# Key halves by way of a scratch tensor in device memory, in an eight-core attention and mixing kernel

## The chip, the cores and the metric

The kernel runs on all 8 cores of one Trainium2 chip, each with its own share of the queries. The time is the device time of the slowest core, in microseconds (us). Before the change it was 325.06 us, the median of 3 runs (323.99 to 325.91). A core has five engines with instruction streams of their own: PE (TensorE, matmuls and transposes), DVE (VectorE), ACT (ScalarE), POOL (GpSimd) and SP (SyncE, which here does nothing but issue transfers). Transfers run on 16 DMA engines.

## What is computed

The input x is 4096 tokens of 256 numbers. The reference, cut to what matters:

```python
# attention, 16 heads of 16, causal
n = layernorm(x)
q, k, v = n @ wq.T, n @ wk.T, n @ wv.T
scores = q_h @ k_h.T / 4             # per head h; -10000 where key is later than query
x = x + (softmax(scores) @ v_h).merged @ wo.T
# channel mixing over neighbouring tokens
n = layernorm(x)
prev = n shifted by one token
r = sigmoid((mu_r * n + (1 - mu_r) * prev) @ W_r.T)
h = square(relu((mu_k * n + (1 - mu_k) * prev) @ W_k.T))
out = x + r * (h @ W_v.T)
```

## The kernel before, in words

Every core makes keys and values of all 4096 tokens, in 8 chunks of 512, and queries of its own tokens alone. Its queries lie in 8 runs of 63 spread over the sequence and one short "mini" run of 17, worked in 4 ranges (R) of two runs each, and each range in 4 groups (g) of 4 heads: 16 units (R, g), numbered 4R + g.

Scores are wanted at more than 16-bit precision from 16-bit matmuls. So a projected chunk of keys is split into a high half (ScalarE's cast, line 701) and a low half (VectorE's subtraction, line 855), both float16. They lie in `halves`, of which there are three slots (`HSLOTS`), 128 partitions by 2 x 512 numbers for each half: 64 partitions for the even heads (e = 0) and 64 for the odd ones. The score matmul contracts over rows of `keys`: for each e there are three bands of 16 rows (high, high, low, against high, low, high of the queries), then 9 rows that hide later keys, then 2 rows that subtract the row maximum. So each half of a chunk must be moved from 64 partitions to bands of 16 partitions with four heads beside one another. `put_band` (line 464) does this with DMAs within the chip's SBUF, 128 KB each: per chunk, two bands of the high half and one of the low half for each e, six copies. For chunks 6 and 7 (`PACED_CHUNKS`) each copy is a step of its own, "band", which also waits for VectorE's maxima that stand ahead of it in the order (line 547). Queries are placed by the same function.

For each unit, TensorE first computes scores for maxima only (line 1079), VectorE reduces each bank to a row maximum (line 873), GpSimd splits the negated maxima into parts, TensorE turns them, ScalarE copies the turned rows to `max_turned` (line 714, two buffers, `TURNED_SLOTS`), and SP loads them into the last two rows of `queries` ("m_load", line 562). The copy of a unit waits for the load of the unit two earlier to have landed (line 711). Then come the scores (line 985), the exponentials (ScalarE, line 730), the product with the values (line 1150), and for each range the output projection and the mixing.

The order is written out by hand: `ORDER` is a string of letters, one for each step, and each letter takes the next step of its stream (loads, keys, queries, values, maxima, scores, products, tokens; `make_streams`, line 137). Every engine goes through this one plan and does its part of each step, in order; the banks of PSUM are handed out by the plan too. SP issues, all in one queue: the loads of weights and x, the rows that hide keys ("rows_load"), the copies into the bands ("bands", line 531), the loads of maxima, the late weights, and the outputs. A maximum that first reads a chunk waits for its bands (`wait_bands`, line 475), and a slot of `halves` is used again when the copies of the chunk three earlier have landed (`free_halves`, line 457).

Of the kernel before, what the change touches and what calls it, by code (L numbers as in the profile page):

```python
# [27 lines left out]
DK = D // H  # L28
# [108 lines left out]
def make_streams():  # L137

    def normal(which):
        return [("stats", which), ("rstd", which), ("scale", which)]  # L140

    def turned(which):
        return [("xturn", which, c) for c in range(NC)] + ([("xturn_mini",)] if which == "q" else [])

    def projected(which):
        steps = [("project", which, oc) for oc in range(2)] + ([("project_mini",)] if which == "q" else [])
        if which in PACED_CHUNKS:
            return steps + [("band", which, n, e) for n in range(PARTS) for e in range(2)]
        return steps + [("bands", which)]

    def rows(*parts):
        return [("rows_load", which) for which in parts]

    loads = [("w_load", "wk"), ("x_load", 0), ("w_load", "wq"), ("xqp_load",), ("x_load", 1), ("w_load", "wv"), ("x_load", 2)]
    loads += rows("q", 0) + [("x_load", 3)] + rows(1)
    for j in range(4, NT):
        loads += [("x_load", j)] + rows(j - 2)
    loads += rows(NT - 2, NT - 1)
    keys = [("wstat", "wk"), ("stats", 0), ("rstd", 0), ("wscale", "wk"), ("first_scale",), ("wturn", "wk")] + normal(1)
    for j in range(NT):  # L160
        keys += turned(j) + (normal(j + 2) if j + 2 < NT else []) + projected(j)
    queries = [("wstat", "wq"), ("beta",)] + normal("q") + [("wscale", "wq"), ("wturn", "wq")] + turned("q") + projected("q")

    values = [("wstat", "wv"), ("wscale", "wv"), ("wturn", "wv")]
    values += [step for j in range(NT) for step in [("ones", j)] + [("value", j, k) for k in range(TB)]]

    maxima, scores, sums = [], [], []
    for R, g in UNITS:
        maxima += max_steps(R, g) + [("negmax", R, g), ("turn_max", R, g), ("m_load", R, g)]
        for b in range(len(BLOCKS[R])):  # L170
            scores += [(kind, R, g, b, h) for h in range(2) for kind in ("half", "score")]
            sums.append(("pv", R, g, b))
            if b == 0 and R == 0:
                scores.append(("score", R, g, -1, 2))
                sums.append(("mini_pv", g))
        sums.append(("ctx_out", R, g))

    tokens = [("late_load",), ("xq_load", TILES[0])]
    for n, t in enumerate(TILES):
        if t == RANGES - 1:  # L180
            tokens += [("ctx_turn", t, 0, 2), ("back", t, 0, 1), ("ctx_turn", t, 2, 3), ("ctx_turn", t, 3, 4), ("back", t, 1, 2)]
        else:
            tokens += [("ctx_turn", t, 0, GROUPS), ("back", t, 0, NC)]
        tokens += [("xq_load", TILES[n + 1])] if n + 1 < len(TILES) else []
# [6 lines left out]
ORDER = (  # L191
    "lkkkqlklklqlkqllkkkvkqlvkqkkklkvlllkkkvkqvkqkkqvkkkqqkkkkqvvvvklqqlkqkkvvlkkvklkklkvklmmmvvvvvmmmkkv",
    "mkmmkvmmmmkmmkmmkmmkkvmkkvmkmvmmmmkmmmmmkfkkkkkmmmlmmmmmmmmkkvmmssmmmmvvkmfmvmmsssmmmsssspkpmssmmmmp",
    "mpsssvssvmmmmkssmmppmskslmmppssmmkvsssmkssmppmmssssvmmmmkssspmpmssmmssmppmssmmmvssmmvmpssmpkmmmsspmm",
    "mssssfpmfmfsmsmmpssmmsspmsmsfpmmmmfkssssmmppfmmmssvmfffksspmmmkmmsmsfmmssfmssssmmpmmvmmssmfssmpmmmvs",
    "fmspssmmmmmmpfsspfmmmmssssmmppmssmsmmfsmfmmssmmpsmssfmspsmsmmvfsssmsmmpffpmpmmmfssffmmssmssmmfpsmsss",
    "mmpvfmmsskmsspmsmsfmmvmssssmmpmmmmssmppmssmfmmkvfmmmspsmmssmsmksmssmpmsmsmmpssssmlmpmssmssmmpmmsmmms",
    "pmmssmfvsspmmmspsmmssfsmskmmpmmssmpssmssmkmfmffmsmspsmsmmpssssmmpmssmmsspmmsmspmfmssmmmpmmsssspmmmmf",
    "mmssmsspmmssfssmmsmspssmmsfsmssmpmsmsmmppssmmvssmmmpmmmssmpssfssmmssmpmmmsssspmmmmssmmsspmmssmsspmsm",
    "smssmssmpmmssmsspmfmspsmmmsspmmssmsspmmssmssmpmfmssmmpmmsssspmmmsmsmmpssmmmpssmmssssmmmsspmmmspsmssp",  # L200
    "mmsmsfssmmssmpmmmssmfsspssmmmsspssmsmmmsfpmfffpssssffssssssmpppssssfpsssspsspssfsspsssssspsssspfsspf",
    "fpfpfffffffffff",
)


# [16 lines left out]
def attention_mix(nc, a):  # L222
# [50 lines left out]
    with ExitStack() as ctx:  # L273
# [6 lines left out]
        def sem(name):  # L280
            return ctx.enter_context(nc.semaphore(name))
# [152 lines left out]
        maxima_before = {step: sum(s[0] == "max" for s in plan[0:plan.index(step)]) for step in plan if step[0] == "band"}  # L434
# [29 lines left out]
        def put_band(eng, which, band, low, heads=(0, 1)):  # L464

            for e in heads:
                rows, from_rows = slice(64 * e + DK * band, 64 * e + DK * (band + 1)), slice(64 * e, 64 * e + 64)
                if which == "q":
                    to, source = queries[rows], (q_lo if low else q_hi)[from_rows]
                else:  # L470
                    to, source = keys[rows, :, which], (lo if low else hi)[from_rows, which % HSLOTS]
                eng.dma_start(to.rearrange("d q o t -> d q (o t)"), source.rearrange("k o t -> k (o t)"))\  # L472
                    .then_inc((low_placed if low else high_placed)[part_of[which]], 16)

        def wait_bands(eng, which):

            part = part_of[which]
            eng.wait_ge(high_placed[part], 16 * 4)
            eng.wait_ge(low_placed[part], 16 * 2)
            eng.wait_ge(rows_placed[part], 16 * 2)  # L480

        def queries_of(g, x, e, columns):

# [21 lines left out]
        def _(sp):  # L505
            for step in plan:
# [14 lines left out]
                elif kind == "rows_load":  # L521
                    which = step[1]
                    for e in range(2):
                        rows = slice(64 * e + KR, 64 * e + KM)
                        if which == "q":
                            sp.dma_start(queries[rows], a["query_rows"]).then_inc(rows_placed[part_of[which]], 16)
                        else:
                            sp.dma_start(keys[rows, :, which].rearrange("k q o t -> k q (o t)"),
                                         a["key_rows"][:, which].unsqueeze(1).broadcast_to([KM - KR, PAIRS // 2, 2 * T]))\
                                .then_inc(rows_placed[part_of[which]], 16)  # L530
                elif kind == "bands":
                    which = step[1]
                    sp.wait_ge(hi_ready, number["project", which, 1] + 1)
                    if which == "q":
                        sp.wait_ge(hi_mini_ready, 1)
                    for band in (0, 2) if which == "q" else (0, 1):
                        put_band(sp, which, band, False)
                    sp.wait_ge(lo_ready, number["project", which, 1] + 1)
                    if which == "q":
                        sp.wait_ge(lo_mini_ready, 1)  # L540
                    put_band(sp, which, 1 if which == "q" else PARTS - 1, True)
                elif kind == "band":
                    _, which, band, e = step
                    low = band == PARTS - 1
                    sp.wait_ge(lo_ready if low else hi_ready, number["project", which, 1] + 1)

                    sp.wait_ge(max_done, maxima_before[step])
                    put_band(sp, which, band, low, (e,))
# [768 lines left out]
```

## Time and profile before

| | |
|---|---|
| median of 3 runs | 325.06 us |
| the profiled execution | 324.79 us, its span on the slowest core 323.1 us |
| spans of the 8 cores | 320.7 to 323.1 us |
| busy share of the span: PE, DVE, ACT, POOL | 94%, 76%, 67%, 20% |
| DMA, mean over the span | 17.76 MB in 10642 packets, 55 GB/s |
| keys<-halves: copies, KB each, median from issue to landing | 48, 128.0, 4.5 us |
| values<-core_x (loads of x): count, KB each, median to landing | 8, 512.0, 12.9 us |

"Span" is from the first to the last instruction of a core. PE's busy share counts a matmul from its start to a modelled end. DMA share is the mean busy share of a core's 16 DMA engines. "Idle before" in a row is the time for which an engine stood still ahead of an instruction, with what ended it. "SPq" is SP's queue of DMA issues: an entry's time is that of issuing, not that of moving the data.

### The profile page before, as it was taken

How to read it: one execution, taken by the hardware profiler on the slowest of the kernel's cores; microseconds unless marked ns; L12 is line 12 of the kernel's file. 1: busy time of each engine (PE TensorE's matmuls, PEld its weight loads, DVE VectorE, ACT ScalarE, POOL GpSimd, SP SyncE). 2: the span in 40 equal slices, each digit the busy share in tenths (PEclk: the TensorE clock that was granted, in tenths of full speed). 3: DMA queues.
4: the chain of work that ended last, by engine and by line, in shares of the span. 5: the costliest groups of instructions: out<-in, count | busy, mean ns of one | idle time of the engine just before them, and what ended most of it. 6: DMA issues, size and time to landing. Idle time of an engine off the chain costs nothing.

```text
span 323.1 us, 15259 instructions; the slowest of 8 cores (320.7 to 323.1 us)
## 1 busy us (share of the span) xinstructions
PE 303.8 (94%) x6796; PEld 212.7 (66%) x6796; DVE 244.3 (76%) x538; ACT 217.4 (67%) x317; POOL 63.1 (20%) x195
## 2 busy tenths in 40 slices
PE   8799997889999999999999999899999999999985
PEld 8545664555677676766666767667776676678763
DVE  3965444899868779798988989998998998971032
ACT  1334443333587886786778687888979988899932
POOL 5296312343121211102020101110101102020010
PEclk9759999999999999999999999999999999999999
DMA  6956999975723000000000110000000000000000
GB/s 161 297 136 97 142 146 144 184 133 162 113 53 90 6 4 4 4 18 21 19 4 6 36 35 26 21 18 6 21 4 4 20 4 4 2 4 10 17 2 17
DMA packets 10642, 17.76 MB, mean 55 GB/s; under 512 B 2202, under 2 KB 5226, under 8 KB 10554
## 3 DMA queue, kind: packets, MB, share of 16 engines
q1 hardware_dynamic: 10272, 16.63, 25.6%
q8 instruction: 54, 0.88, 1.2%
q0 software_dynamic: 160, 0.08, 0.2%
q14 instruction: 12, 0.10, 0.1%
q10 hardware_dynamic: 144, 0.07, 0.1%
HBM read 9.02 MB, written 0.53 MB: 30 GB/s over the span
## 4 chain that ended last, share of the span: by engine, by line
PE 59%; DVE 19%; ACT 7%; DMA 6%; issue 6%; SPq 2%; POOL 1%; POOLq 0%; DVEq 0%; ACTq 0%
PE ctx_ps L1150 16%; DVE row_max L873 12%; PE banks L1079 10%; PE banks L985 9%; PE banks L1041 8%; ACT probs L730 6%; PE banks L1061 5%; DMA values<-core_x 4%; PE banks L1198 3%; DVE bn L787 2%; DMA early<-core_wq 2%; PE banks L1217 2%; PE banks L1025 1%; SPq L472 1%; PE banks L1092 1%
## 5 line engine op out<-in xcount | busy, mean ns | idle before, releaser
L873 DVE TENSOR_REDUCE row_max<-banks 128x1 f32<-128x512 f32 x288 | 177.8, 681 | 19.3 <-PE banks L1079 12.7
L730 ACT ACTIVATE probs<-banks,pow_out 128x1008 f32<-128x1008 f32 (+3 forms) x164 | 162.2, 1040 | 26.6 <-PE banks L985 25.6
L1150 PE MATMUL ctx_ps<-probs,values 128*32 128x126 f32 (+1 forms) x2656 | 81.7, 264 | 0.5 <-POOL probs L660 0.4
L1079 PE MATMUL banks<-keys,queries 59*64 59x512 f16 (+3 forms) x704 | 77.9, 356 | 3.3 <-issue 2.1
L985 PE MATMUL banks<-queries,keys 59*64 59x126 f16 (+1 forms) x2656 | 69.5, 215 | 2.8 <-ACT probs L730 1.2
L1150 PEld LDWEIGHTS ctx_ps<-probs,values 128*32 128x32 f32 x2656 | 62.8, 109 | 13.4 <-issue 8.8
L985 PEld LDWEIGHTS banks<-queries,keys 59*64 59x64 f16 x2656 | 51.1, 106 | 21.8 <-issue 6.4
L660 POOL TENSOR_SCALAR_AFFINE_SELECT probs<-probs 62x126 f32<-62x126 f32 x64 | 18.7, 293 | 123.8 <-ACT probs L730 123.6
L1079 PEld LDWEIGHTS banks<-keys,queries 59*64 59x64 f16 x704 | 26.7, 105 | 23.5 <-issue 8.7
L1041 PE MATMUL banks<-shared,wkT 128*128 128x512 f32 x64 | 33.4, 660 | 1.5 <-DVE row_max L873 0.8
L1061 PE MATMUL banks<-wvT,shared 128*128 128x256 f32 x128 | 33.4, 392 | 0.0
L701 ACT CAST halves<-banks 128x512 f16<-128x512 f32 x16 | 9.4, 586 | 28.7 <-PE banks L1041 28.6
L1061 PEld LDWEIGHTS banks<-wvT,shared 128*128 128x128 f32 x128 | 22.5, 189 | 6.8 <-issue 3.5
L695 ACT COPY values<-banks 128x256 f32<-128x256 f32 x32 | 12.0, 374 | 16.4 <-PE banks L1061 12.6
L1041 PEld LDWEIGHTS banks<-shared,wkT 128*128 128x128 f32 x64 | 12.4, 207 | 14.1 <-issue 12.4
L855 DVE TENSOR_TENSOR halves<-banks,halves 128x512 f16<-128x512 f32 x16 | 11.0, 689 | 12.9 <-ACT halves L701 12.9
L642 POOL TENSOR_SCALAR neg_max<-neg_max 128x4 f32<-128x4 f32 (+1 forms) x16 | 3.3, 203 | 59.2 <-DVE neg_max L880 59.2
L612 POOL TENSOR_TENSOR rstd<-var_eps,half_minus 128x4 f32<-128x4 f32 (+1 forms) x10 | 9.7, 969 | 22.6 <-DVE var_eps L847 22.6
L625 POOL TENSOR_SCALAR values<-values,rstd 128x256 f32<-128x256 f32 x28 | 13.1, 484 | 0.5
L787 DVE BATCH_NORM_STATS2 bn<-values 128x6 f32<-128x256 f32 x32 | 11.2, 409 | 2.5 <-DMA values<-core_x 2.5
L968 PE MATMUL banks<-eye_big,tri 62*64 62x62 f16 (+1 forms) x144 | 12.0, 188 | 0.0
L888 DVE RECIPROCAL recip<-banks 126x16 f32<-126x16 f32 (+3 forms) x7 | 1.6, 224 | 12.4 <-PE banks L1166 12.2
(120 smaller groups left out, 233.3 us busy)
## 6 DMA issues: line engine op xcount, KB each, us to landing
keys<-halves SPq DMA_DIRECT2D x48, 128.0 KB, 4.5
values<-core_x SPq DMA_DIRECT2D x8, 512.0 KB, 12.9
keys<-core_key_rows SPq DMA_DIRECT2D x16, 88.0 KB
shared<-core_xqp SPq DMA_DIRECT2D x1, 640.0 KB, 9.7
queries<-ctx_sb SPq DMA_DIRECT2D x4, 144.0 KB, 6.5
queries<-max_turned SPq DMA_DIRECT2D x32, 1.0 KB
shared<-core_xq SPq DMA_DIRECT2D x4, 126.0 KB
out<-shared SPq DMA_DIRECT2D x4, 126.0 KB
```

Of the source, the lines that this page charges most:

```text
L625: last = nc.gpsimd.tensor_scalar(src[0:p], src[0:p], rstd[0:p, i:i + 1], 1.0, ALU.mult, ALU.mult)
L660: nc.gpsimd.affine_select(own, own, [[0, 2], [1, RC]], ALU.is_ge, 0.0, base=-1, channel_multiplier=-1)\
L695: nc.scalar.copy(dst, bank[:, 0:D].rearrange("p (h d) -> p h d", d=DK)).then_inc(v_ready, 1)
L730: nc.scalar.activation(probs[:, s % PSLOTS, :, 0:w], banks[:, low:low + 2, 0:w], ACT.Exp, scale=pow_out[:, 5:6]).then_inc(probs_ready, 1)
L787: last = nc.vector.bn_stats(bn[0:p, i], src)
L873: nc.vector.reduce_max(row_max[:, slot, e, n, c:c + 1], bank, AXX).then_inc(max_done, 1)
L968: return nc.tensor.matmul(dst, left, right, start=False, stop=True, tile_position=tile_position)
L985: last = nc.tensor.matmul(banks[head_rows(half, 64), bank_of[score] + e, at:at + TQ - first], keys_of(g, h, e, P * kb + 64 * half, 64), by ...
L1041: last = nc.tensor.matmul(bank, wT[name][:, c, P * oc:P * (oc + 1)], xqT[:, c, 0:QM] if which == "q" else xT[:, which, c], start=(c == 0), ...
L1061: last = nc.tensor.matmul(bank[:, 0:D], xT[:, j, c, P * k:P * (k + 1)], wT["wv"][:, c], start=(c == 0), stop=(c == NC - 1))
L1079: last = nc.tensor.matmul(bank[head_rows(x, 64), at:at + w], queries_of(g, x, e, slice(RS * r, RS * (r + 1))), keys_of(g, x, e, T * c, w), ...
L1150: last = nc.tensor.matmul(ctx_ps[32 * i:32 * i + 32, first:TQ], values[:, v0:v0 + 32], probs[:, slots[x], e, at:at + TQ - first], start=(k ...
```

## The change

The copies of keys within SBUF go. A new tensor `kept` in device memory holds, for every chunk, e and half, 64 rows of 1024 float16. For each chunk, "bands" now issues one store for each half, of all 128 partitions, to `kept[which, :, low]`. A new step, "place", waits for both stores of its chunk and issues four loads, two for each e: one of 32 rows (the high and the low band), one of 16 rows (the high band again). The bands of the keys are now high, low, high, and those of the queries high, high, low; the queries are still copied within SBUF. A slot of `halves` is free when the stores have landed. Chunks 6 and 7 are treated like the others, without waits for maxima. `ORDER` is a new one, so every engine's steps stand in another order in places. In it "place" of chunk 0 comes five steps behind "bands" of chunk 0, with two loads of SP between them; later ones come directly behind, or with one or two of SP's steps between, apart from chunk 7's. The first load of a unit's maxima stands behind "place" of chunk 3, the second behind that of chunk 4, the third behind that of chunk 5, the sixth behind that of chunk 6. The load of x for chunk 4 stands between "bands" and "place" of chunk 0, those of chunks 5 to 7 behind "bands" of chunk 2 and later.

```diff
-PACED_CHUNKS = (6, 7)
...
-        if which in PACED_CHUNKS:
-            return steps + [("band", which, n, e) for n in range(PARTS) for e in range(2)]
         return steps + [("bands", which)]
...
-        keys += turned(j) + (normal(j + 2) if j + 2 < NT else []) + projected(j)
+        keys += turned(j) + (normal(j + 2) if j + 2 < NT else []) + projected(j) + [("place", j)]
...
-    "lkkkqlklklqlkqllkkkvkqlvkqkkklkvlllkkkvkqvkqkkqvkkkqqkkkkqvvvvklqqlkqkkvvlkkvklkklkvklmmmvvvvvmmmkkv",
+    "kkkllqlkqkqlkqqlkvkkklvklqlkkkklvvlkkllqqkkkkkqqvkkkqqvqkqkkkvvkkkvkkkvvlvvlmvkkkmmlmvvmkvkvlkkkkllv",
...
-        high_placed = [sem(f"high_placed{p}") for p in range(len(PARTS_OF_KEYS))]
-        low_placed = [sem(f"low_placed{p}") for p in range(len(PARTS_OF_KEYS))]
+        queries_placed = sem("queries_placed")
+        halves_kept = [sem(f"halves_kept_{j}") for j in range(NT)]
+        keys_placed = [sem(f"keys_placed_{j}") for j in range(NT)]
...
             if which != "q" and which >= HSLOTS:
-                part = part_of[which - HSLOTS]
-                eng.wait_ge(low_placed[part], 16 * 2)
-                eng.wait_ge(high_placed[part], 16 * 4)
+                eng.wait_ge(halves_kept[which - HSLOTS], 16 * 2)
...
+            if which == "q":
+                eng.wait_ge(queries_placed, 16 * 6)
+            else:
+                eng.wait_ge(keys_placed[which], 16 * 4)
+            eng.wait_ge(rows_placed[part_of[which]], 16 * 2)
...
                 elif kind == "bands":
                     which = step[1]
...
+                    for low, source in enumerate((hi, lo)):
+                        sp.wait_ge(lo_ready if low else hi_ready, number["project", which, 1] + 1)
+                        sp.dma_start(a["kept"][which, :, low],
+                                     source[:, which % HSLOTS].rearrange("p o t -> p (o t)")).then_inc(halves_kept[which], 16)
+                elif kind == "place":
+                    which = step[1]
+                    sp.wait_ge(halves_kept[which], 16 * 2)
+                    for e in range(2):
+                        sp.dma_start(keys[64 * e:64 * e + 2 * DK, :, which].rearrange("d q o t -> d q (o t)"),
+                                     a["kept"][which, e].rearrange("h (d q) t -> (h d) q t", q=PAIRS // 2)).then_inc(keys_placed[which], 16)
+                        sp.dma_start(keys[64 * e + 2 * DK:64 * e + 3 * DK, :, which].rearrange("d q o t -> d q (o t)"),
+                                     a["kept"][which, e, 0].rearrange("(d q) t -> d q t", q=PAIRS // 2)).then_inc(keys_placed[which], 16)
...
+    args["kept"] = nc.dram_tensor("kept", (NT, 2, 2, RS, 2 * T), F16, kind="Internal").ap()
```

## Rows read from the trace of the kernel before

**Rows 1.** The page, part 1: busy us, share of the span, instructions.
```profile
PE 303.8 (94%) x6796; PEld 212.7 (66%) x6796; DVE 244.3 (76%) x538; ACT 217.4 (67%) x317; POOL 63.1 (20%) x195
```

**Rows 2.** The page, part 2: busy share of the DMA engines, 40 equal slices.
```profile
DMA  6956999975723000000000110000000000000000
```

**Rows 3.** Stretches: length, busy us (instructions) of each engine, clock, DMA share, GB/s.
```profile
8.00:16.00 8.00, 5.74 (x31) 4.12 (x30) 7.34 (x35) 2.57 (x5) 1.71 (x2) 0.77 0.99 297
...
32.00:40.00 8.00, 8.00 (x35) 5.45 (x34) 3.49 (x13) 3.73 (x9) 2.95 (x6) 1.00 0.96 136
...
48.00:56.00 8.00, 6.29 (x35) 3.98 (x37) 3.27 (x5) 2.32 (x6) 1.99 (x5) 1.00 1.07 140
56.00:64.00 8.00, 7.14 (x69) 4.03 (x63) 6.32 (x18) 2.63 (x6) 2.10 (x7) 1.00 1.02 187
64.00:72.00 8.00, 6.89 (x77) 4.54 (x77) 7.93 (x21) 3.46 (x7) 3.91 (x11) 1.00 0.76 137
```

**Rows 4.** The chain of waits, 44 to 72 us: start, us, what.
```profile
48.43 12.33 DMA values<-core_x
...
62.72 3.67 DVE row_max L873 x6
```

**Rows 5.** SP's queue in order of time: start, us of issuing with waits inside, entries.
```profile
23.58 11.57 SPq L472 DMA_DIRECT2D keys<-halves  x12
...
39.79 2.44 SPq L472 DMA_DIRECT2D queries<-ctx_sb  x4
...
43.54 3.72 SPq L472 DMA_DIRECT2D keys<-halves  x6
...
61.93 0.73 SPq L562 DMA_DIRECT2D queries<-max_turned  x1
...
72.56 0.67 SPq L562 DMA_DIRECT2D queries<-max_turned  x1
...
75.33 0.47 SPq L551 DMA_DIRECT2D late<-core_wo  x1
...
82.90 0.67 SPq L562 DMA_DIRECT2D queries<-max_turned  x1
...
108.42 12.83 SPq L562 DMA_DIRECT2D queries<-max_turned  x4
```

**Rows 6.** DMA in 40 slices, 172.9 to 174.9 us: mini output, 17 rows.
```profile
GB/s 0 0 0 0 0 0 20 20 20 0 0 20 0 41 20 20 20 20 20 41 20 20 20 20 0 0 0 0 0 0 0 0 0 0 0 0 0 0 0 0
DMA packets 18, 0.02 MB, mean 9 GB/s; under 512 B 1, under 2 KB 18, under 8 KB 18
```

**Rows 7.** DMA in 40 slices, 154.4 to 156.4 us: load of 126 rows, 1 KB each.
```profile
GB/s 0 0 20 61 184 143 164 123 82 123 225 246 328 226 287 164 103 41 41 21 0 0 0 0 0 0 0 0 0 0 0 0 0 0 0 0 0 0 0 0
```

**Rows 8.** DMA from 25 to 32 us: the copies of chunk 0.
```profile
DMA packets 467, 0.76 MB, mean 109 GB/s; under 512 B 96, under 2 KB 96, under 8 KB 467
```

**Rows 9.** DMA from 187.2 to 189.2 us: one copy of 128 KB; share of 16 engines.
```profile
DMA packets 83, 0.13 MB, mean 66 GB/s; under 512 B 19, under 2 KB 19, under 8 KB 83
## 3 DMA queue, kind: packets, MB, share of 16 engines
q1 hardware_dynamic: 83, 0.13, 22.0%
```

**Rows 10.** SP's waits (total, times, longest us), and an output's issue in its queue.
```profile
SPq L273 <- DMA out<-shared: 1.6, 1, 1.6
...
230.88 0.35 SPq L568 DMA_DIRECT2D out<-shared  x1
```

**Rows 11.** ScalarE in order of time: its copies of turned maxima, units 2 to 4.
```profile
77.02 0.46 ACT L714 COPY max_turned<-banks 4x384 f16<-4x384 f16 x1
...
83.38 0.47 ACT L714 COPY max_turned<-banks 4x384 f16<-4x384 f16 x1
...
95.60 0.36 ACT L714 COPY max_turned<-banks 4x256 f16<-4x256 f16 x1
```

**Rows 12.** TensorE in order of time: scores, line 985.
```profile
121.58 0.42 PE L985 MATMUL banks<-queries,keys 59*64 59x126 f16 x16
```

**Rows 13.** Stretches of 40 us, columns as in rows 3.
```profile
200.00:240.00 40.00, 38.52 (x1116) 27.43 (x1116) 37.01 (x71) 33.86 (x44) 4.33 (x16) 1.00 0.05 14
```

More of the change, by code:

```diff
@@ L191 @@
 ORDER = (
-    "lkkkqlklklqlkqllkkkvkqlvkqkkklkvlllkkkvkqvkqkkqvkkkqqkkkkqvvvvklqqlkqkkvvlkkvklkklkvklmmmvvvvvmmmkkv",
[L193 to L202, printed above, removed]
+    "kkkllqlkqkqlkqqlkvkkklvklqlkkkklvvlkkllqqkkkkkqqvkkkqqvqkqkkkvvkkkvkkkvvlvvlmvkkkmmlmvvmkvkvlkkkkllv",
+    "kmvkvkmmvmmmmmvkkmmmmkkmmkkkvmkkvvmmkkmmmmmkmmmmkkkkkkmmmmlmmmmmmmkkvmmmssmmssmsmmsmsmmvmsvmsppssfmm",
+    "mpmmmpssvsssmmmsmsppmsmsmmvssmmpspksmkmmssspmfmssmvmmmssppsmmmpsmssmsppmssmmssppkmmssmlkfmmssvmmmssm",
+    "mpmssssfpmmmmfpmmssssfmssmmsmsfpmmpfssmvmkssmmppmmssmfffkvmmmsmsmpmsmsmmfssmmfmssmmmmpsmsfssmpmmvmsm",
+    "spssmmfssvmmmssfpmmmmssfmmfpmsmsmsspmsmsmfmspmsfpssmmpmmssmvfmssmssfpfssmmfmfssmmmfpmmpssmmmsspmfmss",
+    "msvksfmmvssmmpmsmsmmpmsmmspssmsmsfmmmssmmpfssssppmmmmssmmfmmssmmvssmmpssmmssmpmsmmmspssmmsmspmmssmss",
+    "pmmsmfsvmmmmsmsppmssmmssfpssmssmmpmffsfmmspmssmmssmssmpmsmsmsspmlsmsmsksmpmmssmpmfssmmfmmssssmpmmmms",
+    "spmmssfssmmpssmssmmpmsmmmspssmmsspmfssmmvmspsmmsspmmssmmsspmssmmmmpssmmmpssfmssmmmsmspssmmsmspmssmfm",
+    "ssmmsspmssmmsspmmssmsmmmpsmpssmmsspmssmmssmfpmmmsspmmssmsspmmmmssmmpsmmmmspssmssmmsspmmpssssmfmssmms",
+    "smpmmsssspfmmssmpssmmmsspmsmsmsmmmmfssspfmfpfssmfssfssssssppspsssfssspsssspsssffpsssspsspssssssfpfpp",
+    "fpfffffffffff",
 )
@@ L432, in attention_mix @@
                        "attn": x2_ready, "turn2": mix_ready, "up": relu_ready, "gate": tanh_ready, "down": y_ready}
-        maxima_before = {step: sum(s[0] == "max" for s in plan[0:plan.index(step)]) for step in plan if step[0] == "band"}
         mixed_through = {t: sum(step[0] == "turn2" for step in plan[0:plan.index(("mix", t))]) for t in TILES}
@@ L459, in free_halves, with put_query_band @@
             if which != "q" and which >= HSLOTS:
-                part = part_of[which - HSLOTS]
-                eng.wait_ge(low_placed[part], 16 * 2)
-                eng.wait_ge(high_placed[part], 16 * 4)
-        def put_band(eng, which, band, low, heads=(0, 1)):
-            for e in heads:
-                rows, from_rows = slice(64 * e + DK * band, 64 * e + DK * (band + 1)), slice(64 * e, 64 * e + 64)
[L468 to L473, printed above, removed]
-        def wait_bands(eng, which):
[L477 to L480, printed above, removed]
+                eng.wait_ge(halves_kept[which - HSLOTS], 16 * 2)
+        def put_query_band(eng, band, low):
+            for e in range(2):
+                rows, from_rows = slice(64 * e + DK * band, 64 * e + DK * (band + 1)), slice(64 * e, 64 * e + 64)
+                source = (q_lo if low else q_hi)[from_rows]
+                eng.dma_start(queries[rows].rearrange("d q o t -> d q (o t)"), source.rearrange("k o t -> k (o t)"))\
+                    .then_inc(queries_placed, 16)
+        def wait_bands(eng, which):
+            if which == "q":
[3 more added lines that the diff above has]
+            eng.wait_ge(rows_placed[part_of[which]], 16 * 2)
         def queries_of(g, x, e, columns):
@@ L530, in _ @@
                                 .then_inc(rows_placed[part_of[which]], 16)
+                elif kind == "bands" and step[1] == "q":
+                    sp.wait_ge(hi_ready, number["project", "q", 1] + 1)
+                    sp.wait_ge(hi_mini_ready, 1)
+                    for band in (0, 1):
+                        put_query_band(sp, band, False)
+                    sp.wait_ge(lo_ready, number["project", "q", 1] + 1)
+                    sp.wait_ge(lo_mini_ready, 1)
+                    put_query_band(sp, 2, True)
@@ L531, in _ @@
                 elif kind == "bands":
                     which = step[1]
[L533 to L548, printed above, removed]
+                    for low, source in enumerate((hi, lo)):
[5 more added lines that the diff above has]
+                    sp.wait_ge(halves_kept[which], 16 * 2)
+                    for e in range(2):
+                        sp.dma_start(keys[64 * e:64 * e + 2 * DK, :, which].rearrange("d q o t -> d q (o t)"),
+                                     a["kept"][which, e].rearrange("h (d q) t -> (h d) q t", q=PAIRS // 2)).then_inc(keys_placed[which], 16)
+                        sp.dma_start(keys[64 * e + 2 * DK:64 * e + 3 * DK, :, which].rearrange("d q o t -> d q (o t)"),
+                                     a["kept"][which, e, 0].rearrange("(d q) t -> d q t", q=PAIRS // 2)).then_inc(keys_placed[which], 16)
```

## The prediction, made before the changed kernel ran

> **What bounds the kernel now.** I read the page first: TensorE is busy 94% of the span [rows 1], so work put beside it can win little. Then the slices: the DMA engines are busy only in the first third, where the keys are made and spread [rows 2]. Then that third in stretches of 8 us: from 32 to 64 us the DMA share is about 1.0, while TensorE still works 6.3 to 8.0 us of each 8 [rows 3] (of four such stretches the second is left out). From 48 to 72 us it stands for 1.71 + 0.86 + 1.11 = 3.7 us; the chain of waits there passes through a load of 12.33 us and the maxima behind it [rows 4]. That is about all that better key traffic can give back. The view that decides is SP's queue, in order [rows 5]: the key copies, the loads of x, and the loads of the maxima all leave from it, one behind another, and a waiting entry stops them all. No entry of it waits for an earlier transfer today.
>
> **What each chunk does afterwards.** Six copies of 128 KB go. In their place come two stores of 256 KB (SBUF to the scratch tensor), one new wait on SP for both to have landed, and four loads (two of 256 KB, two of 128 KB). Issuing costs the same, 3.72 us for six [rows 5], 0.62 each. The six copies of q stay. What counts is how long the two stores take, because SP stands still for it, eight times.
>
> **How long a store takes.** Its scratch side, `kept[which, :, low]`, is [2, 64, 1024]: the head half e comes first, and the stride between the halves is not the rows' own, so this 2 cannot be folded away. Its chip side is 128 partitions. The trace shows what a leading size does. The store of the mini output, 17 rows of 1 KB, moves at about 20 GB/s, one packet to a slice of 50 ns [rows 6]; a load of 126 rows of the same 1 KB has peaks of 246 to 328 GB/s [rows 7]. A transfer with 128 in front gets 297 GB/s at a DMA share of 0.99 [rows 3], 18.6 for each of 16 engines: the 17 rows had one engine. So I read that a transfer is split evenly by its leading dimension (17 cannot be split evenly over 2 to 16 engines, 126 and 128 can), and that the side with 2 in front lets it use two engines. No transfer of before has 2 in front and a long body, so the bounds are wide. With all 16 engines the 512 KB of a chunk take 1.8 us (297 GB/s) to 4.8 us (109 GB/s, the mean of the copies from 25 to 32 us [rows 8]). With two engines a 2 KB packet costs at most about 0.110 us (share 22.0% of 16 engines over 2 us, 7.04 us, for 64 such packets and 19 small ones [rows 9]), in a copy whose 16 engines write into 16 partitions at once; twice the 0.050 us that 1 KB at 20 GB/s takes is 0.10; without such rivals I take 0.090. Each engine carries 64 packets of each store: 128 x 0.090 = 11.5 us a chunk (9.6 at 0.075, 14.1 at 0.110, and 30 if the crowded 140 GB/s over 16 engines [rows 3] were the rate). Issue, start and receipt add about 2.0 us: 0.35 us of issue and 1.6 us of waiting for the last output [rows 10]. That makes 13.5 us from the first store's issue to the end of the wait.
> The Trainium skill, "DMA: Bandwidth & Descriptors", section "Why a DMA increments its semaphore by 16 and not by 1", says that a DMA gets the largest number of engines up to 16 that divides the slowest dimension of both its sides. By that rule 2 and 128 give two engines, and the trace's 17 rows on one agree.
>
> **The sum.** Times are of the traced execution, which took 324.8 us (span 323.1; the median of the runs is 325.06, 0.3 more). The first halves are ready at 23.6 us [rows 5]; nothing before that changes in kind.
> Chunk 0: 23.6 + 13.5 + 4 x 0.62 = 39.6. From then on the stores stand in the two engines' queues behind the loads just issued for the chunk before: 384 packets on 16 engines, 24 each at 0.11 us, 2.6 us, of which some 2.0 are left. So a chunk costs SP 2.0 + 13.5 + 2.5 = 18.0 us; q's six copies (3.7 us) and some loads fit within the waits.
> Chunk 1 ends at 57.6 and chunk 2 at 75.6. Two row loads and one of x, three issues at about 0.5 us like a late weight's 0.47: 77.1. Chunk 3: 95.1. The load of the first maxima (four issues of about 0.66 us, 2.6; today from 61.93): 97.7. Chunk 4: 115.7, second maxima 118.3 (today from 72.56). Chunk 5: 136.3, third 138.9 (today from 82.90). Then two row loads, the fourth maxima, seven late loads and the fifth maxima (two issues), 1.0 + 2.6 + 3.3 + 1.4: 147.2. Chunk 6: 165.2. A late load and the sixth maxima, 0.5 + 1.4: 167.1, today 108.42 [rows 5].
> What waits for these: ScalarE has two buffers for turned maxima, so its copy for a unit waits until the load of the unit two earlier has landed, and everything behind on ScalarE (all the exponentials) waits with it; then the banks fill and TensorE stands. Today the copies of units 2, 3 and 4 run at 77.02, 83.38 and 95.60 [rows 11]. The copy of unit 4 would wait for the third load, landed at about 140: 44 us late. Unit 5's scores, which by the count of their matmuls start at 121.58 [rows 12], need the sixth load, landed at about 168: 46 us late. The new order has the same steps near these points (the copy of unit 4 after most scores of unit 1). TensorE can do some 3 us of maxima and one pair of scores ahead while it is blocked. Behind unit 5 nothing waits for a store close by: chunk 7's placing stands far behind its stores in the new order, and its cover is all of the work between. TensorE is busy 38.52 us of 40 in the emptiest of the stretches from 120 to 280 us [rows 13], so the delay is not made good: 324.8 + 43 = **368 us**.
> Edits costed at nothing: halves come free sooner (the slot waits for the stores, not the copies), but ScalarE would ask for a slot only after SP has let it; if that cover failed it would add to the same wait. The pacing waits of chunks 6 and 7 on VectorE's maxima go; TensorE covers them today, and what is late next is the load of the maxima, as above. The re-sorted order of the other engines I bound at minus 3.7 us (the holes above) to plus 3 us, and take at zero. A granted clock below full, as the 0.77 of 8 to 16 us [rows 3] where TensorE stood for 2.3 us in 8, may come back while it is blocked; it would add a few us.
>
> **Rivals.**
> *All 16 engines work on the stores, and nothing moves.* For it: if the two sides are matched differently from what I read, 512 KB take 4.8 us + 2.0. The queue then runs: chunk 1 placed at 46 (q's copies leave at 39.79 [rows 5]), chunk 2 at 55.5, chunk 3 at 66.4, first maxima loaded at 69, second 82, third 94. The copies that need them run at 77.02, 83.38 and 95.60: just covered. 322 to 329 us. Against it: the leading 2.
> *It is faster.* Same, at 297 GB/s: a store is 0.9 us, the loads of x no longer queue behind short-armed copies that move about 140 GB/s at a full share, and the 3.7 us of holes go: 321 us. It decides only if the stores cost SP under about 4 us a chunk.
> *Slower, but mildly.* 16 engines, but the 4.2 MB written beside a full DMA share from 32 to 64 us: 4 chunks x 512 KB at 140 GB/s is 15 us more of DMA, some 10 of it on the first maxima: 330 to 342 us.
> *Far slower.* Two engines at the crowded rate, 30 us a chunk: 18.5 more on each of six chunks, about 480 us; against it: while SP waits it issues nothing that could crowd them.
>
> **How the numbers follow.** Two engines as summed 0.75, mild 0.06, far slower 0.04, no change 0.08, faster 0.07. The first case's own range is 345 to 400: 0.075 and 0.110 us a packet change seven chunks by -1.9 and +2.6 us each, that is -13 and +18, and the order and clock do the rest. For 8 in 10 I widen it to 340 to 405, which takes in a part of the mild case. Within 0.5% is what a measurement of this kernel cannot tell from no change; most of the no-change case lies there, the rest of it is slower. Faster 0.07, same 0.07, slower 0.86.
>
> **What would show it.** In SP's queue after the change: the wait in front of a chunk's first load, some 11 to 15 us long each time for the first seven chunks, under 4 us if I am wrong on the engines. In the DMA view: long stretches at about 40 to 50 GB/s and a share near 0.12 while SP waits, against about 1.0 before. First scores not at 83 us but well beyond 100, with idle time of TensorE and VectorE between 60 and 170 us that ends on ScalarE's copy of the maxima. Stores that land 3 to 5 us after their issue, or a first load of maxima issued before 75 us, would sink the forecast; an unchanged queue with a changed time would say that the new order decides.

## The result: 376.4 us, 15.8% slower, and the profile after

The changed kernel takes 376.41 us (median of 4 runs, 375.31 to 377.64) against 325.45 us before on the same chip: ratio 1.158, 95% interval 1.152 to 1.163, or +51 us. The forecast was 368 us, range 340 to 405. The profiled execution took 377.64 us, with a span of 375.8 us on core 4. On the chips used here some executions, of the kernel before too, had some of the cores some per cent longer than the others, at a lower clock; ratios leave these out. Below, a cost in us beside a ratio is (ratio - 1) x 325.

The page of the changed kernel, parts 1 to 3, answering to [rows 1, 2]:

```profile
PE 330.8 (88%) x6796; PEld 230.1 (61%) x6796; DVE 246.2 (66%) x538; ACT 217.8 (58%) x317; POOL 63.4 (17%) x195
...
PE   8799529579966869989999999999899999999995
...
PEclk9699957858875858888888889999899999999999
DMA  6913674564242342430000001005000000000000
```

The instructions are the same in number. TensorE is busy 27 us longer and idle 26 us longer (375.8 - 330.8 = 45.0 against 323.1 - 303.8 = 19.3). The idle slices lie in the first two fifths, and the DMA engines, which were nearly full in the first third before, are mostly at 2 to 7 tenths there: taken together they are not the limit, most of them stand empty. The clock row is below 9 for most of the first 60%.

SP's waits, one line (total, times, longest):

```profile
SPq L542 <- DMA kept<-halves: 63.7, 7, 12.1
```

and the chain of waits, whose first half is made of the same thing:

```profile
23.26 12.05 DMA kept<-halves
...
38.51 13.27 DMA kept<-halves
...
95.63 12.53 DMA kept<-halves
...
114.08 12.58 DMA kept<-halves
```

SP's queue on core 4, answering to [rows 5]; L536 are the stores, L542 the first load of a "place", L464 the copies of queries, L559 the loads of maxima:

```profile
22.15 1.61 SPq L536 DMA_DIRECT2D kept<-halves  x2
...
35.33 0.65 SPq L542 DMA_DIRECT2D keys<-kept  x1
...
39.16 6.39 SPq L464 DMA_DIRECT2D queries<-ctx_sb  x4
...
72.73 1.75 SPq L536 DMA_DIRECT2D kept<-halves  x2
...
89.72 0.59 SPq L542 DMA_DIRECT2D keys<-kept  x1
...
92.27 0.72 SPq L559 DMA_DIRECT2D queries<-max_turned  x1
...
95.07 1.08 SPq L536 DMA_DIRECT2D kept<-halves  x2
108.17 0.59 SPq L542 DMA_DIRECT2D keys<-kept  x1
...
110.72 0.69 SPq L559 DMA_DIRECT2D queries<-max_turned  x1
...
130.54 0.70 SPq L559 DMA_DIRECT2D queries<-max_turned  x1
...
157.90 1.41 SPq L559 DMA_DIRECT2D queries<-max_turned  x2
```

From the stores' issue to the first load is 13.2 us in chunk 0 (22.15 to 35.33) and 13.1 us in chunk 4 (95.07 to 108.17), and as much in chunks 5 and 6; in chunks 1 to 3 it is 13.9, 14.5 and 17.0 us (the last from 72.73 to 89.72). The loads of maxima, today's 61.93, 72.56 and 82.90 [rows 5], leave at 92.27, 110.72 and 130.54. How the stores move is seen in the DMA view from 100 to 102 us, where nothing else runs:

```profile
DMA packets 50, 0.10 MB, mean 51 GB/s; under 512 B 0, under 2 KB 0, under 8 KB 50
## 3 DMA queue, kind: packets, MB, share of 16 engines
q1 hardware_dynamic: 50, 0.10, 13.1%
```

13.1% of 16 engines is 2.1 engines; 2.1 x 2 us over 50 packets is 0.084 us a packet.

ScalarE in order of time, its copies of turned maxima for units 3 and 4, answering to [rows 11]; the brackets are its idle time before and what ended it:

```profile
115.63 0.47 ACT L711 COPY max_turned<-banks 4x384 f16<-4x384 f16 x1 [7.09 <-DMA queries<-max_turned]
...
134.30 0.36 ACT L711 COPY max_turned<-banks 4x256 f16<-4x256 f16 x1 [5.32 <-DMA queries<-max_turned]
```

and TensorE's longest waits:

```profile
PE banks L1076 <- issue: 11.3, 1, 11.3
PE banks L982 <- ACT max_turned L711: 11.1, 2, 6.8
PE banks L1076 <- DMA keys<-kept: 6.4, 1, 6.4
```

Three sorts of lateness show. The 11.3 us end at 54.39 us with the first maximum, and what it lacked was the queries: the keys of chunk 0 had landed by 42.4 us, and of the 96 landing events of the queries' copies, issued from 39.16 us behind the stores of chunk 1, 84 had come by 51.7 us and the last twelve, one after another, from 52.3 to 54.3, once those stores had landed. The 6.4 us are for keys that have not been placed. And the scores (L982) stand for ScalarE, which stands for a load of maxima that has not left SP. Stretches of 8 us on core 4, columns as in [rows 3]:

```profile
96.00:104.00 8.00, 7.69 (x57) 4.28 (x56) 6.39 (x12) 2.58 (x5) 1.55 (x7) 0.81 0.13 42
112.00:120.00 8.00, 3.85 (x63) 2.48 (x64) 2.25 (x4) 3.35 (x5) 0.59 (x2) 0.50 0.29 65
144.00:152.00 8.00, 8.00 (x265) 6.49 (x259) 5.71 (x12) 6.14 (x11) 1.68 (x7) 0.81 0.14 51
200.00:208.00 8.00, 7.96 (x221) 5.70 (x213) 7.65 (x16) 5.50 (x6) 0.84 (x2) 0.81 0.08 21
```

and of core 3 for the last two of them:

```profile
144.00:152.00 8.00, 7.89 (x276) 6.21 (x279) 5.61 (x11) 6.18 (x11) 1.97 (x8) 1.00 0.14 48
...
200.00:208.00 8.00, 7.55 (x221) 5.51 (x218) 7.10 (x18) 6.20 (x11) 1.68 (x5) 1.00 0.02 5
```

While SP waits, the share is 0.13 at 42 GB/s. From 112 to 120 us TensorE stands for more than half the time and the granted clock is 0.50, its lower level (1.2 GHz). Core 3 is back at 1.00, the upper level (2.4 GHz), from 144 us; core 4 stays at 0.81, between the two, past 200 us. Cores 2, 6 and 7 are like core 3; cores 0, 1 and 5 are like core 4.

### The profile page after: what moved, and what is told of

Read it like the earlier page. It is cut to its first block, busy times and chain, and to the rows that moved or that the text cites. A ratio compares the mean times of both kernels' runs of the same rounds, so it can differ in the third digit from the quotient of the medians.

```text
span 375.8 us, 15229 instructions; the slowest of 8 cores (364.0 to 375.8 us)
## 1 busy us (share of the span) xinstructions
PE 330.8 (88%) x6796; PEld 230.1 (61%) x6796; DVE 246.2 (66%) x538; ACT 217.8 (58%) x317; POOL 63.4 (17%) x195
## 4 chain that ended last, share of the span: by engine, by line
PE 45%; DMA 22%; DVE 16%; SPq 8%; issue 4%; ACT 3%; POOL 1%; POOLq 0%; DVEq 0%; ACTq 0%
DMA kept<-halves 18%; PE ctx_ps L1147 15%; DVE row_max L870 9%; PE banks L982 9%; PE banks L1076 9%; DMA values<-core_x 4%; PE banks L1058 3%; PE banks L1195 3%; ACT probs L727 3%; DVE bn L784 2%; SPq L542 2%; SPq L544 2%; PE banks L1214 2%; SPq L521 1%; PE banks L1038 1%
## 5 line engine op out<-in xcount | busy, mean ns | idle before, releaser
L1076 PE MATMUL banks<-keys,queries 59*64 59x512 f16 (+3 forms) x704 | 84.5, 391 | 19.9 <-issue 11.3
L1147 PE MATMUL ctx_ps<-probs,values 128*32 128x126 f32 (+1 forms) x2656 | 87.9, 275 | 2.3 <-issue 2.1
L982 PE MATMUL banks<-queries,keys 59*64 59x126 f16 (+1 forms) x2656 | 79.1, 223 | 12.1 <-ACT max_turned L711 11.1
L982 PEld LDWEIGHTS banks<-queries,keys 59*64 59x64 f16 x2656 | 58.5, 112 | 30.9 <-issue 10.4
L1147 PEld LDWEIGHTS ctx_ps<-probs,values 128*32 128x32 f32 x2656 | 66.8, 114 | 15.3 <-issue 10.8
L1058 PE MATMUL banks<-wvT,shared 128*128 128x256 f32 x128 | 41.2, 462 | 0.0
L1038 PE MATMUL banks<-shared,wkT 128*128 128x512 f32 x64 | 34.9, 687 | 1.3 <-ACT shared L681 0.7
L1058 PEld LDWEIGHTS banks<-wvT,shared 128*128 128x128 f32 x128 | 26.9, 226 | 9.7 <-issue 4.6
L681 ACT COPY shared<-banks 128x512 f32<-128x512 f32 x16 | 9.1, 594 | 13.6 <-PE banks L1022 13.6
L609 POOL TENSOR_TENSOR rstd<-var_eps,half_minus 128x4 f32<-128x4 f32 (+1 forms) x10 | 9.7, 971 | 38.7 <-DVE var_eps L844 36.3
L711 ACT COPY max_turned<-banks 4x256 f16<-4x256 f16 (+1 forms) x16 | 6.2, 385 | 15.0 <-DMA queries<-max_turned 12.4
```

What stands on the lines that cost most here:

```text
L982: last = nc.tensor.matmul(banks[head_rows(half, 64), bank_of[score] + e, at:at + TQ - first], keys_of(g, h, e, P * kb + 64 * half, 64), by ...
L1038: last = nc.tensor.matmul(bank, wT[name][:, c, P * oc:P * (oc + 1)], xqT[:, c, 0:QM] if which == "q" else xT[:, which, c], start=(c == 0), ...
L1058: last = nc.tensor.matmul(bank[:, 0:D], xT[:, j, c, P * k:P * (k + 1)], wT["wv"][:, c], start=(c == 0), stop=(c == NC - 1))
L1076: last = nc.tensor.matmul(bank[head_rows(x, 64), at:at + w], queries_of(g, x, e, slice(RS * r, RS * (r + 1))), keys_of(g, x, e, T * c, w), ...
L1147: last = nc.tensor.matmul(ctx_ps[32 * i:32 * i + 32, first:TQ], values[:, v0:v0 + 32], probs[:, slots[x], e, at:at + TQ - first], start=(k ...
```

## The experiments

**Stores over all engines.** The one suspected part: each store split in two, so that no 2 leads.

```diff
-                        sp.dma_start(a["kept"][which, :, low],
-                                     source[:, which % HSLOTS].rearrange("p o t -> p (o t)")).then_inc(halves_kept[which], 16)
+                        for e in range(2):
+                            sp.dma_start(a["kept"][which, e, low],
+                                         source[64 * e:64 * e + 64, which % HSLOTS].rearrange("p o t -> p (o t)")).then_inc(halves_kept[which], 16)
```

> The changed kernel with each half stored by two transfers, one for each e, of 64 rows on both sides, in place of one with [2, 64] in front; loads, order and waits as they are. Two-engine theory (the store is slow because its scratch side leads with 2): the wait ahead of a chunk's first load falls from about 12 us to 2 to 4 us, the load of the first maxima is issued near 70 us in place of 92, the granted clock is back near 0.99, and the time is 321 to 330 us. Rival (writing to device memory and reading back is slow in itself, by receipt and bandwidth): the waits stay above 8 us and the time above 345 us. Rival (the new order costs): waits short, time still above 335 us.

Measured: ratio 1.033 (1.021 to 1.046), +11 us; the lowest run is 335.97 us. SP's wait for stores, the issues of stores from 62 to 66 us (size, median us to landing), and its first load of maxima:

```profile
SPq L543 <- DMA kept<-halves: 14.9, 7, 4.0
```

```profile
kept<-halves SPq DMA_DIRECT2D x4, 128.0 KB, 2.7
```

```profile
68.69 0.73 SPq L560 DMA_DIRECT2D queries<-max_turned  x1
```

The same bytes land in 2.7 us, SP waits 14.9 us in place of 63.7, and 40 of the 51 us go. That is the cause of most of the loss, shown by its removal. But 11 us stay, more than was expected.

**The new order alone**, with the copies within the chip kept:

```diff
-                    for low, source in enumerate((hi, lo)):
...
-                elif kind == "place":
...
+                    for band in (0, 2):
+                        put_key_band(sp, which, band, False)
+                    sp.wait_ge(lo_ready, number["project", which, 1] + 1)
+                    put_key_band(sp, which, 1, True)
```

> The changed kernel's order and freed pacing, but the keys copied within SBUF as before (six copies a chunk, no scratch tensor; the step place does nothing). Two-engine theory: the order by itself is worth little, 321 to 330 us, granted clock about 0.99. Rival (the new order carries a good part of the 51 us): above 335 us.

Measured: ratio 1.026 (1.007 to 1.046), +8.5 us, runs of 333.33 and 335.82 us: a miss. Two runs leave a wide interval, 2 to 15 us; but the eight cores' spans have a mean of 330.0 and 330.6 us in them, against 322.1 to 322.5 in the three runs of the kernel before that the ratio takes in. Its longest wait of TensorE, and its stretch from 40 to 48 us (columns as in [rows 3]):

```profile
PE banks L1076 <- issue: 4.7, 1, 4.7
```

```profile
40.00:48.00 8.00, 3.35 (x18) 2.39 (x16) 0.69 (x1) 1.52 (x5) 0.05 (x1) 0.82 1.07 133
```

The same stretch of the kernel before:

```profile
40.00:48.00 8.00, 8.00 (x31) 4.92 (x30) 3.44 (x12) 3.37 (x7) 1.02 (x1) 1.00 1.05 148
```

In the new order TensorE stands ahead of the first maximum: on all eight cores it works 3.1 to 4.2 us of these 8, where it worked 7.7 to 8.0. The wait ends at 47.52 us, when the last of the queries' copies has landed (47.43); the keys of chunk 0 had been there since 30.5. The new order, with the pacing waits of chunks 6 and 7 gone, costs some 8 us by itself; no run parts these two.

**TensorE kept streaming.** Matmuls whose results nobody reads fill three of its waits; they leave the output as it was.

```diff
+            def fill(waves):
+                for _ in range(waves):
+                    nc.tensor.matmul(ctx_ps[:, 256:256 + P], ones[:], ones[:], start=True, stop=True)
...
+                        fill(40)
                         wait_bands(pe, "q")
...
+                        if chunk == 2:
+                            fill(36)
                         wait_bands(pe, chunk)
...
+                    if other[0] == "turn_max" and unit(*other[1:]) == 3:
+                        fill(50)
                     wait_released(pe, other)
```

> The changed kernel with matmuls that nothing reads ahead of three of TensorE's long waits (40 before the first maximum, 36 before chunk 2 is first read, 50 before the scores that wait for unit 3's turned maxima), to keep TensorE at work there. Clock theory (about 14 us of the loss come after the last queue wait at 134 us, from a granted clock of 0.81 that follows the idle stretches): the granted clock of the slowest core rises from 0.86 to above 0.93 and the time falls to 360 to 369 us; the copy of unit 4's maxima stays at 132 to 138 us, as the stores set it. Rival (the clock has another cause, or TensorE's clock is not what limits after 134 us): 374 to 382 us.

Measured: ratio 1.143 (1.131 to 1.154), lowest 372.49 us, some 4 us under the change and between the two readings. Spans and granted clocks of three cores:

```profile
core 2: 373.5 us, clock 0.910
core 3: 374.9 us, clock 0.908
...
core 6: 365.7 us, clock 0.977
```

Six of the cores have 0.96 to 0.98 (0.86 to 0.94 in the changed kernel), yet they take 365.2 to 370.9 us: most of the 51 us is there at a clock close to full. The mean span of the eight is 369.8 us here, and 367.4 to 368.7 in the other three runs of the ratio, against 369.7 to 369.9 in the changed kernel. What a higher clock can give back is the work behind the waits, and two cores kept 0.81 there all the same.

**The loads of maxima taken off SP**, issued by GpSimd:

```diff
-                elif kind == "m_load":
-                    sp.wait_ge(max_turned_ready, unit(R, g) + 1)
-                        sp.dma_start(to[:, :, RS * 2 * R:RS * (2 * R + 2)], turned[:, :, 0:2 * RS]).then_inc(m_loaded[unit(R, g)], 16)
...
+                elif kind == "m_load":
+                    pool.wait_ge(max_turned_ready, unit(R, g) + 1)
+                        pool.dma_start(to[:, :, RS * 2 * R:RS * (2 * R + 2)], turned[:, :, 0:2 * RS]).then_inc(m_loaded[unit(R, g)], 16)
```

> The changed kernel with the loads of the maxima issued by GpSimd in place of SP, so that they stand behind no store; stores still as they are. Theory (the queue holds back both the keys and the loads of maxima; the chunks' placing stays late): TensorE's waits at 109 and 130 us for ScalarE's copies go (11 us), the waits for keys at 43 and 70 us stay, 355 to 368 us. Rival (the loads of maxima alone carry the delay): 325 to 345 us. Rival (only the placing of the keys counts): 373 to 380 us.

Measured: ratio 1.119 (1.110 to 1.127), median 364.21 us, 12 us under the change, as expected. TensorE's longest waits and ScalarE's copy for unit 4:

```profile
PE banks L1076 <- DMA queries<-early: 12.7, 1, 12.7
PE banks L1076 <- DMA keys<-kept: 7.7, 1, 7.7
```

```profile
123.78 0.34 ACT L711 COPY max_turned<-banks 4x256 f16<-4x256 f16 x1
```

No wait for a load of maxima stands ahead of the copy any more, and it is still 28 us later than before [rows 11]. So the maxima held up in SP's queue are the last wait, not the only one: the waits for the queries' bands and the keys' bands, which come earlier, stay, and most of the lateness with them.

**The order of before, with the way through memory**, once with the split stores, once with the stores as in the change. SP places a chunk at its next step that is not a load of x, rows or weights.

```diff
+            unplaced = []
...
+                if kind in ("bands", "band", "m_load", "late_load", "xq_load", "out"):
+                    while unplaced:
+                        place(sp, unplaced.pop())
```

> The scratch tensor with split stores (one transfer for each e and half, 64 rows on both sides) in the order of the kernel before; a chunk's loads are issued at SP's next step that is not a load of x, of rows or of weights, and the pacing waits are gone. Theory (two engines cost some 39 us and the new order the other 8 or 9; the way through device memory is free once it has all engines): 320 to 328 us, as before the change or a little under it. Rival (writing and reading device memory costs some us that the new order hides): 330 to 336 us.

Measured with split stores: ratio 1.046 (1.042 to 1.051), +15 us, above both readings. SP's wait for stores:

```profile
SPq L474 <- DMA kept<-halves: 24.9, 8, 7.6
```

> The same with the changed kernel's own stores, [2, 64] in front: scratch tensor on two engines in the order of the kernel before. Theory (order and engines add): 360 to 372 us, SP's wait for the stores about 12 us a chunk. Rival (the new order was made worse by the late keys, or it hid some of them): above 376 or below 355 us.

Measured with the stores of the change: ratio 1.193 (1.187 to 1.199), +63 us, above what the main theory allowed, and in the range of its rival. SP's wait, and TensorE's two longest:

```profile
SPq L474 <- DMA kept<-halves: 90.5, 8, 16.7
```

```profile
PE banks L1085 <- issue: 18.4, 1, 18.4
PE banks L1085 <- DMA keys<-kept: 10.4, 1, 10.4
```

Two engines cost 48 us in the old order and 40 in the new. That the new order hides part of late keys is one reading; but SP's queue shows another cause in the rule of this run: the queries' copies are issued at 55.66 us, behind the wait for chunk 1's stores, and in the changed kernel at 39.16, ahead of it, and the 18.4 us are the wait ahead of the first maximum. No run parts the two. The way through memory with quick stores costs 15 us in the old order, with that rule, and some 2 in the new (11 less 8.5, no more than the intervals allow by chance). The two parts of the change do not add up: each alone costs 8 to 15 us, both together 11.

**The 2 moved from the stores to the loads.** The layout of the scratch tensor is turned over: a store is one run of 128 rows, but the load of 32 rows now leads with 2.

```diff
-                        sp.dma_start(a["kept"][which, :, low],
+                        sp.dma_start(a["kept"][which, low].rearrange("e p t -> (e p) t"),
...
-                                     a["kept"][which, e].rearrange("h (d q) t -> (h d) q t", q=PAIRS // 2)).then_inc(keys_placed[which], 16)
+                                     a["kept"][which, :, e]).then_inc(keys_placed[which], 16)
```

> The changed kernel with the two middle dimensions of the scratch tensor exchanged (half first, then e). The stores are then one run of 128 rows; the loads of 32 rows get [2, 64] in front on the scratch side. Two-engine theory: SP's wait falls to 2 to 4 us a chunk, the loads are the slow ones (13 us of two engines' time a chunk), and as SP does not wait for them the loads of the maxima come early again: first near 70 us; only the keys land late: 338 to 358 us, well under the 376 of the changed kernel. Rival (the stores are slow because they write device memory, whatever their shape): SP's wait stays above 8 us and the time near 376 us. Rival (it is the waiting for keys, not SP's queue, that costs): 365 us and more.

Measured: ratio 1.147 (1.141 to 1.154), +48 us: a miss, in the range of the rival that put the cost on the waiting for keys. SP's waits, and its queue at chunks 0 and 1:

```profile
SPq L542 <- DMA kept<-halves: 44.7, 7, 10.5
```

```profile
22.53 1.69 SPq L536 DMA_DIRECT2D kept<-halves  x2
...
26.27 0.75 SPq L542 DMA_DIRECT2D keys<-kept  x1
...
28.43 6.00 SPq L544 DMA_DIRECT2D keys<-kept  x1
34.48 1.05 SPq L536 DMA_DIRECT2D kept<-halves  x2
...
49.78 0.67 SPq L542 DMA_DIRECT2D keys<-kept  x1
```

In chunk 0 the stores are quick (3.7 us from issue to the first load), so the layout is what decides. But in chunk 1 SP waits again. Of the 32 landing events of its two stores 28 had come by 38.1 us and the last four only at 48.6 to 49.8 us: the parts of the stores that fell to the two engines with the slow loads stood in line behind them (these loads' last landing events came from 47.7 to 48.5 us). Here, as with the queries' copies above, a transfer over 16 engines was as late as the fullest of them. So SP's queue was held as well as the keys, and the run does not part the two.

**The loads of maxima off SP, with quick stores**: the edit of the fourth experiment on the first, the fifth and the second, to see whether what is left over is SP's queue.

> As the change, with the stores split so that they spread over all 16 engines (four stores a chunk), and the loads of maxima issued by GpSimd in place of SP. Theory A, what is left over after the split (about 11 us over the kernel before) is SP's queue still being late with the loads of maxima: about 11 us come back, 323 to 329 us. Rival B, it is lost earlier, where the keys are made and spread (transfers that crowd one another, TensorE waiting for them at the first maxima, and a lower granted clock after it), and the loads of maxima come in time: nothing changes against the split alone, 333 to 341 us.

> The order of before with the way through device memory, stores split over 16 engines, and the loads of maxima issued by GpSimd. Theory A, the 15 us that this way costs in the old order are SP's waits delaying the loads of maxima: 324 to 331 us. Rival B, they are keys that arrive later at TensorE in the first 65 us and the clock after it: 336 to 342 us, as with the loads of maxima on SP.

> The new order with copies within the chip, and the loads of maxima issued by GpSimd. SP waits for no transfer here, so by theory A nothing changes: 331 to 337 us. If the new order's own cost of about 8 us sits in how late SP's queue comes to the loads of maxima (behind loads of x and rows), it falls to 324 to 329 us.

Measured: 1.031 (1.025 to 1.036), 1.050 (1.038 to 1.061) and 1.036 (1.027 to 1.044). All three stay where they were, so theory A falls, and for the order alone the second reading falls. What is left is not the maxima's place in SP's queue. Where it is lost can be read from unit 5's first score, the 425th of the 2656 score matmuls. As the mean of the eight cores it starts at 120.3 us in the kernel before, at 127.7 with split stores, 126.1 with the maxima off SP too, 128.3 with the order alone and 132.4 with split stores in the old order; from there to the end these take 202.2 to 203.4 us, against 201.8. (With the maxima off SP, the order alone has 129.8 and 203.3 us, the old order 133.2 and 205.2.) So most of it is lost ahead of that point, as rival B has it; of the causes that rival B names none was tested by itself. Which steps of the new order make it so was not found; no version here beats the kernel before.

## Why the prediction came out as it did

**Two engines: right.** 13.1% of 16 is 2.1 engines, and splitting the stores removes the loss. The turned-over layout shows the rule from the other side: with 128 rows in front on both sides chunk 0's stores were quick, and the transfers that led with 2 became the slow ones. The Trainium skill, "DMA: Bandwidth & Descriptors", section "Why a DMA increments its semaphore by 16 and not by 1", gives a DMA the largest number of engines up to 16 that divides the slowest dimension of both its sides; the trace agrees with 2.1 engines for 2 and 128.

**The length of a store: right, a little long.** 0.084 us a packet in place of 0.090, so 128 packets take 10.7 us (11.5 forecast); with issue, start and receipt the wait ends after 13.1 to 13.2 us (13.5) where nothing crowds the stores.

**SP's queue: right in kind, the queue term too large.** The sum gave each chunk's stores 2.0 us for standing behind the loads of the chunk before. Chunks 1 and 2, whose stores follow those loads directly, show 0.7 and 1.3 us of it (13.9 and 14.5 against 13.2), and chunk 3, with loads of rows and x beside its stores, 3.8 (17.0). From chunk 4 on loads of maxima or other entries stand between, and nothing of it is left: chunk 4 costs SP 13.1 + 2.55 = 15.65 us (95.07 to 110.72, the loads of the second maxima following at once), where the sum had 18.0. The first, second, third and sixth loads of maxima left at 92.27, 110.72, 130.54 and 157.90 us, forecast at 95.1, 115.7, 136.3 and 165.7, so 3 to 8 us early.

**What waits: right in the main.** ScalarE's copy for unit 4 came at 134.30 us, after 5.32 us of standing for the third load: 38.7 us late (44 forecast). Unit 5's scores start within this group of TensorE's, whose first 20 matmuls are still unit 4's:

```profile
164.52 0.65 PE L982 MATMUL banks<-queries,keys 59*64 59x126 f16 x36
```

The 21st starts at 164.73 us, 43.2 us later than the 121.58 of before [rows 12]; the forecast had 46 late, and 43 after 3 us of work done ahead. Their load had landed at 163.6 us (168 forecast), so on this core they did not stand for it; on core 7 they did, for 0.4 us. The waits ahead of the maxima (11.3 and 6.4 us) were not in the text, and that the longest was for the queries, whose six copies were said to "fit within the waits", was missed; they end before unit 4's copy and lie within the 38.7. That 43 and 43.2 agree so well is luck in part: the queue ran some 4 us ahead of the sum, and the 3 us of work done ahead show nowhere, since cores at full clock take no less from there to the end than before.

**The rest of the kernel: right on the work, wrong on the clock.** The sum ends with unit 5's scores and adds nothing behind them. From its first score to the end core 4 takes 211.1 us, where the kernel before took 201.5: 9.6 us more. The step that failed is the granted clock, "it would add a few us", which was left out of the sum. On the four cores that were back at 1.00 the same stretch is 201.6 to 203.3 us, and 201.4 to 202.8 on the eight cores before; on the four at 0.81 it is 208.1 to 211.1. It is neither the new order nor the way through memory: with the order alone the stretch is 201.3 to 204.5 us, and with the layout turned over, where order and scratch tensor are the change's and unit 5's scores start at 163 to 170 us, 201.1 to 202.5, with the clock at 1.00 from 160 us. In the run with TensorE kept streaming the six cores of 0.96 to 0.98 take 201.9 to 203.6 us and the two at 0.81 208.2 and 209.8. So what the low clock costs is read from cores at either value, in two executions; no run changed the clock alone, and what holds some cores at 0.81 stays open.

The new order was "bounded at minus 3.7 us to plus 3 us, and taken at zero". Alone it costs some 8 us, outside these bounds, which came from the holes of the kernel before and from nothing that shows how a new order fits. But all of it lies ahead of unit 5's scores (128.3 against 120.3 us), where in the changed kernel the stores set a later time, so that it is within the 43.2 and cannot be added to them.

**The sum.** 324.8 + 43.2 + 9.6 = 377.6, the time of the profiled execution. The forecast had 46 - 3 = 43 and nothing for the clock.

**The rivals.** "All 16 engines, nothing moves" (322 to 329) falls with the 2.1 engines. Its queue came as worked out once 16 engines did work, the first load of maxima at 68.69 us (69), but its promise of the time was wrong, since with 16 engines the kernel is at 336 to 339, in the range of the rival "slower, but mildly" (330 to 342). That one priced it as DMA crowding from 32 to 64 us, which these runs did not test.

## What to carry to other kernels

Before a transfer is moved to another memory, look at the outermost dimension on both of its sides: here two stores of 256 KB with a 2 in front took 13 us where the same bytes, each store split in two, landed in 2.7. Then look at who waits for it in a queue that others share: the price was not the store but everything behind SP's wait, seven times over. A hand-written order that comes with a change is a change of its own: bound it by a run of the order alone, not by the holes of the old one, and see where in the kernel it loses its time before adding it to another delay. And look for a price behind the end of the waits: here half the cores stayed at a low clock there and lost 6 to 10 us.

## What the runs showed of the hardware

An issue that follows a two-engine transfer was itself slow here. An entry of SP's queue for keys or rows takes some 0.5 to 0.6 us; behind the slow load of the turned-over layout it took 6.00 us (28.43, above), and in the changed kernel the loads of rows behind the stores of chunk 3 (72.73, above) show the same in SP's queue:

```profile
74.53 6.92 SPq L521 DMA_DIRECT2D keys<-core_key_rows  x2
```

Two such entries with no stores right ahead of them take under a microsecond:

```profile
71.37 0.93 SPq L521 DMA_DIRECT2D keys<-core_key_rows  x2
```

These entries have no wait in the program, and the longest single one takes 6.5 us (1.7 us in the kernel before). So SP was held even where it had no wait to serve; that the two full engines held it is a reading of the order of the entries, not tested. And a granted clock of 0.81 held on half the cores, the pairs 0, 1 and 4, 5, from 152 to 224 us with TensorE busy 7.0 to 8.0 us of each 8, after waits in which it had been at 0.50 to 0.56 (112 to 120 us). Of the other four, busy 5.6 to 8.0 us of each 8, three had been at 0.50 or 0.51 there as well, and all were at 1.00 in nearly every stretch from 152 us on.
